# Router logits read straight from PSUM, dummy products before the first real one, and a new order of steps

## The diff under test

ScalarE's two copies of logits to `lg` are gone, with their signals. VectorE waits for TensorE's signal in their place and reads the logits from PSUM, and so does the exponential. The first router's negated maximum is made by one reduction with `negate=True`, where it was a reduction and a multiplication. The second router writes its mask by one comparison, broadcast to the three copies, where it was a comparison and a copy. GpSimd first of all sets a new tile of 128 x 512 bfloat16 to zero, and TensorE, before it waits for anything else, multiplies it with itself 14 times into slot 3's second bank; nothing reads the products. All four strings of `ORDER` are new, ScalarE's shorter by 32 digits; the steps of a sequence on an engine keep their order.

```diff
-            "xT2", "logits", "gexp", "shared_silu", "silu", "silu", "maskT", "square", "sumsT", "outsT", "time_part", "lks", "lvs",
+            "xT2", "gexp", "shared_silu", "silu", "silu", "maskT", "square", "sumsT", "outsT", "time_part", "lks", "lvs",
             "xT4", "gate_exp", *attention(2, "q", "v", "probs", "oraw", "probs", "oraw", "oT"),
-            "xT5", "lqs", "probs3", "probs3", "oT3", "xT6", "flg", "fmT", "fact"],
+            "xT5", "lqs", "probs3", "probs3", "oT3", "xT6", "fmT", "fact"],
...
@@ ORDER (first line of each engine, of 3, 7, 7 and 10) @@
     "pool":
-        "012301230123000010121010121232123333223301230123000111222333012301230001001021101231221233332233012301230001"
...
+        "012301230123000001121010121322213332323301230123000111222333012301230000011012101231221323332233012301230001"
...
     "act":
-        "010011223201330122300311021320301201132202301132300213013021213023002101010231103022123021333001233213211230"
...
+        "010011322203130122300311021320302011122320301331200213103021213023021001032110302221031330021332213112302230"
...
     "dve":
-        "021031012323012030100112132203321203130213002110031002210011023302211310233102302031230230102131012131202123"
...
+        "013201012323012031000112132202133203130213002110030122010110203302121301332102230301230203102131012113202123"
...
     "pe":
-        "001101322031201302123020310310102310123201023210123132032201301213032012030130132012132102302013211300200320"
...
+        "001102312031201302132023010310102310123201023201231120232031031321023010231030132102132102302130210301200320"
...
+        warm = stack.enter_context(nc.semaphore("warm"))
...
+        zeros = sb("zeros", [128, 512], BF16)
...
         def _(pool):
+            pool.memset(zeros[:, :], 0.0).then_inc(warm, 1)
             for j, value in enumerate([-0.5, 0.5, 1e-5, 1e-6, 1e-12, 1.0, 1.0, 1.0]):
...
-                def router():
-                    act.wait_ge(ev["gate"][s], nth(n, "gate"))
-                    act.activation(lg[s][:, :], b[s][1][:, 128:128 + NE], ACT.Copy).then_inc(ev["logits"][s], 1)
-
                 def router_exp():
                     act.wait_ge(ev["top"][s], nth(n, "top"))
-                    act.activation(pr[s][:, :], lg[s][:, :], ACT.Exp, bias=sm[s][:, 19:20],
+                    act.activation(pr[s][:, :], b[s][1][:, 128:128 + NE], ACT.Exp, bias=sm[s][:, 19:20],
                                    accum_out=sm[s][:, 20:21]).then_inc(ev["gexp"][s], 1)
 
                 def shared_silu():
...
-                def expert_logits():
-                    act.wait_ge(ev["flogits"][s], nth(n, "flogits"))
-                    act.activation(lg[s][:, 0:NF], b[s][1][:, 128:128 + NF], ACT.Copy).then_inc(ev["flg"][s], 1)
...
                 def top_logit():
-                    dve.wait_ge(ev["logits"][s], nth(n, "logits"))
-                    link(dve.tensor_reduce(sm[s][:, 16:17], lg[s][:, :], AX.X, ALU.max))
-                    dve.tensor_scalar(sm[s][:, 19:20], sm[s][:, 16:17], -1.0, None, ALU.mult).then_inc(ev["top"][s], 1)
+                    dve.wait_ge(ev["gate"][s], nth(n, "gate"))
+                    dve.tensor_reduce(sm[s][:, 19:20], b[s][1][:, 128:128 + NE], AX.X, ALU.max, negate=True)\
+                        .then_inc(ev["top"][s], 1)
...
                 def choose():
 
-                    dve.wait_ge(ev["flg"][s], nth(n, "flg"))
-                    link(dve.tensor_reduce(sm[s][:, 16:17], lg[s][:, 0:NF], AX.X, ALU.max))
-                    link(dve.tensor_scalar(sm[s][:, 19:23], lg[s][:, 0:NF], sm[s][:, 16:17], None, ALU.is_equal))
+                    dve.wait_ge(ev["flogits"][s], nth(n, "flogits"))
+                    logits = b[s][1][:, 128:128 + NF]
+                    link(dve.tensor_reduce(sm[s][:, 16:17], logits, AX.X, ALU.max))
+                    link(dve.tensor_scalar(sm[s][:, 19:23], logits, sm[s][:, 16:17], None, ALU.is_equal))
                     link(dve.scalar_tensor_tensor(sm[s][:, 24:28], sm[s][:, 19:23], -float(NE), k32("iota_up")[:, 0:NF],
                                                   ALU.mult, ALU.add))
                     link(dve.tensor_reduce(sm[s][:, 16:17], sm[s][:, 24:28], AX.X, ALU.min))
-                    link(dve.tensor_scalar(sm[s][:, 19:23], k32("iota")[:, 0:NF], sm[s][:, 16:17], None, ALU.is_equal))
                     by_part = mk[s][:, :].rearrange("p (a c) -> p a c", a=4)
-                    dve.tensor_copy(by_part[:, 0:3, 0:NF], sm[s][:, 19:23].unsqueeze(1).to_broadcast([128, 3, NF]))\
-                        .then_inc(ev["fchosen"][s], 1)
+                    dve.tensor_scalar(by_part[:, 0:3, 0:NF], k32("iota")[:, 0:NF].unsqueeze(1).to_broadcast([128, 3, NF]),
+                                      sm[s][:, 16:17], None, ALU.is_equal).then_inc(ev["fchosen"][s], 1)
 
                 def mask_x():
...
         @block.tensor
         def _(pe):
             ident = k32("ident")
+            pe.wait_ge(warm, 1)
+            for _ in range(14):
+                pe.matmul(b[SLOTS - 1][1], zeros[:, 0:128], zeros[:, :], start=True, stop=True)
```

More of the change, by code:

```diff
@@ L96 @@
     "pool":
-        "012301230123000010121010121232123333223301230123000111222333012301230001001021101231221233332233012301230001"
-        "112223330123012300000110121012321221333322330123012300011122233301230123000010120110123122132333223301230123"
-        "00112233",
+        "012301230123000001121010121322213332323301230123000111222333012301230000011012101231221323332233012301230001"
+        "112223330123012300000111012012312221333322330123012300011122233301230123000010121010123212132332323301230123"
@@ L100 @@
+        "00122133",
     "act":
-        "010011223201330122300311021320301201132202301132300213013021213023002101010231103022123021333001233213211230"
-        "223010001332111003212122033013132201332202013231203123301302100302111302221303320013201102233312210330110213"
-        "200312013122200311332002130130212130230010120101320132021203321330021332123112032203100330211101230121220330"
-        "131322103322020132312031233013201003012113202213302300132011022333121203031102132003201131220201333120201301"
@@ L105 @@
-        "302121302300210101012303120213012333002313222133112022300100233111210033121220301313212033220201321320312301"
-        "323010032101132022133023001320112203133122033011021323002011212302013132302013103021213023002101010132012302"
-        "12301233300132231233112022300103031121130203121220301313201233220201323120312330130120030211130222133323",
-    "dve":
-        "021031012323012030100112132203321203130213002110031002210011023302211310233102302031230230102131012131202123"
[L110 to L115, removed]
@@ L116 @@
-    "pe":
-        "001101322031201302123020310310102310123201023210123132032201301213032012030130132012132102302013211300200320"
[L118 to L126, removed]
@@ new lines @@
+        "010011322203130122300311021320302011122320301331200213103021213023021001032110302221031330021332213112302230"
+        "100033113211020121322003131320213322020132312031233103201032103102213032001320112203331221033011021320032011"
+        "132220330112300213013021213023001201023013012130221330012332123112302230003103211102103121322030131320213322"
+        "020132132031230312301032011302213023001320112203133212033011021320032011123202013312302013013021213020231001"
+        "012301302212301330013322213311202230100203311101203312122003113322013322020132312031230312301032101302213023"
@@ new lines @@
+        "001320112023133122033011021323002011132202013132300213103021213032021001023101320122031133003231223311202203"
+        "010303112121003312122003131322013322020132312031233013201030211320213323",
+    "dve":
+        "013201012323012031000112132202133203130213002110030122010110203302121301332102230301230203102131012113202123"
+        "031322312330231230132001132220132033012123013003112013022133002021131032220133321230312031000112132202331203"
+        "130213002110300102210012103302113021332310220302310230102131012131202123031322312330231230132001132220132033"
+        "012123013003112003122313000221311032202133321230312031000112132202133203130213002110010022310011023302121301"
+        "333201022302301230120113012311202123031322312330321231032100132220132033012120313003112003122133000221113032"
+        "220133321230312031000112132202133203130213002110023102010011203302113022133302102012332031002131012311202132"
+        "031322312330231230132001132220132033101223013003112031022133220033112233",
@@ new lines @@
+    "pe":
+        "001102312031201302132023010310102310123201023201231120232031031321023010231030132102132102302130210301200320"
+        "230110310131001202233231213123132102322023103301303213102103012121020313012130120231323202021320123213020132"
+        "301321301230132031031020312031023102130212231302303210302132012013323120132301031012031012320102320112312320"
```

(12 more changed lines are left out.)

## What the kernel has to compute

```python
x = x + attn0(ln(x))        # 16 heads of 8, causal, ALiBi bias
x = x + xattn0(ln(x), ctx)  # 16 heads of 8 over 120 context rows, then an MLP 128->256->128
x = x + moe0(ln(x))         # below
x = x + attn1(ln(x))        # 16 heads of 8, causal, values scaled by a gate
x = x + xattn1(ln(x), ctx)  # 16 heads of 64
x = x + ffn1(ln(x))         # below

# moe0: 16 experts, the two best of a softmax, used in the order of their index
scores = softmax(xt @ gate_w.T)            # [tokens, 16]
top_w, top_i = top_k(scores, 2)
...
# ffn1: 4 experts, the best one by its logit
logits = x @ W_router                      # [tokens, 4]
expert_idx = argmax(logits, axis=-1)
h = gelu(einsum('th,ehi->tei', x, W1) + b1)
y = (one_hot(expert_idx, 4) picks h) @ Wo + bo + x
y = layernorm(y) * gamma + beta
```

## Where the time went without the edit

| | us |
|---|---|
| time, median of 3 runs | 966.99 |
| time of the profiled execution | 965.93 |
| span in its trace | 964.1 |
| TensorE busy | 914.5 (95%) |
| VectorE busy | 686.6 (71%) |
| ScalarE busy | 425.3 (44%) |
| GpSimd busy | 285.6 (30%) |
| TensorE busy in the first 24 us | 13.22 |
| TensorE busy in the last 24 us | 16.48 |
| mean granted TensorE clock, whole span / last 24 us | 0.995 / 0.89 |

### One profiled run, no edit

The page is one execution under the profiler, slowest core; times in us unless marked ns, Lnnn a source line. Parts: engine busy times, 40 slices in busy tenths (PEclk is TensorE's granted clock), DMA queues, the critical chain, the costliest instruction groups (busy, mean ns, idle before and its releaser), DMA issues.

```text
span 964.1 us, 21181 instructions
## 1 busy us (share of the span) xinstructions
PE 914.5 (95%) x8704; PEld 728.0 (76%) x8704; DVE 686.6 (71%) x1992; ACT 425.3 (44%) x872; POOL 285.6 (30%) x564
## 2 busy tenths in 40 slices
PE   5989999999999999999999999999999999999996
PEld 3657875799766897589966688569996679857996
DVE  5886878665588688866468778876647867786742
ACT  1437445433244745433234583543224466444331
POOL 4112253102611225321442124511152212631015
PEclk9999999999999999999999999999999999999998
DMA  6500000000000000000000000000000000000000
GB/s 198 210 7 2 1 6 5 2 1 1 10 9 6 2 1 7 3 2 2 4 10 12 1 2 4 6 2 2 1 6 7 1 1 2 1 2 2 1 1 12
DMA packets 7856, 13.38 MB, mean 14 GB/s; under 512 B 2288, under 2 KB 6512, under 8 KB 7280
## 3 DMA queue, kind: packets, MB, share of 16 engines
q1 hardware_dynamic: 7760, 12.04, 3.7%
HBM read 10.99 MB, written 1.05 MB: 12 GB/s over the span
## 4 chain that ended last, share of the span: by engine, by line
PE 80%; DVE 7%; ACT 7%; POOL 3%; issue 2%; DMA 1%; SPq 0%; POOLq 0%; DVEq 0%; ACTq 0%
PE banks L841 12%; PE banks L824 10%; PE banks L1016 6%; PE banks L964 5%; PE banks L850 5%; PE banks L1054 5%; PE banks L916 4%; PE banks L885 4%; PE banks L1006 3%; PE banks L994 3%; ACT big L385 3%; PE banks L980 2%; PE banks L987 2%; PE banks L831 2%; DVE top L580 2%; DVE big L581 2%
## 5 line engine op out<-in xcount | busy, mean ns | idle before, releaser
L580 DVE TENSOR_REDUCE top<-banks 128x8 f32<-128x960 f32 (+1 forms) x128 | 151.9, 1186 | 55.9 <-PE banks L1006 25.9
L314 POOL TENSOR_TENSOR rstd<-mean_var,powers 128x1 f32<-128x1 f32 x128 | 24.8, 194 | 519.4 <-DVE mean_var L555 519.4
L385 ACT ACTIVATE big<-banks 120x1024 f32<-120x1024 f32 (+1 forms) x128 | 129.7, 1025 | 107.2 <-PE banks L841 107.1
L581 DVE TENSOR_TENSOR big<-banks,top 128x960 f32<-128x960 f32 (+1 forms) x128 | 152.5, 1191 | 4.4
L841 PE MATMUL banks<-const,big 128*120 128x128 f32 (+1 forms) x1024 | 136.0, 278 | 2.6 <-DVE big L581 2.3
L841 PEld LDWEIGHTS banks<-const,big 128*120 128x120 f32 (+1 forms) x1024 | 113.6, 141 | 22.5 <-issue 11.6
L824 PE MATMUL banks<-extra,q_heads 32*128 32x512 f32 (+1 forms) x384 | 108.4, 641 | 3.7 <-ACT extra L390 2.0
L315 POOL TENSOR_TENSOR rstd<-rstd,powers 128x1 f32<-128x1 f32 x128 | 72.9, 570 | 10.0
L365 ACT ACTIVATE xT<-banks 128x128 f32<-128x128 f32 x80 | 22.2, 278 | 115.7 <-PE banks L785 114.8
L916 PEld LDWEIGHTS banks<-xT,weights 128*128 128x128 f32 x512 | 67.3, 192 | 2.1
L850 PE MATMUL banks<-big,v_ones 128*32 128x128 f32 (+1 forms) x1536 | 59.0, 278 | 10.2 <-ACT big L385 9.9
(11 more groups left out here) (193 smaller groups left out, 1701.5 us busy)
## 6 DMA issues: line engine op xcount, KB each, us to landing
weights<-weights_dram SPq DMA_DIRECT2D x1, 2048.0 KB, 16.4
weights<-weights_dram SPq DMA_DIRECT2D x1, 1801.0 KB, 11.2
weights<-weights_dram SPq DMA_DIRECT2D x1, 1410.0 KB, 19.4
x_in<-x_dram SPq DMA_DIRECT2D x16, 64.0 KB, 1.7
const<-c_dram SPq DMA_DIRECT2D x2, 512.0 KB, 9.4
out_dram<-xl SPq DMA_DIRECT2D x16, 64.0 KB, 1.5
const<-c_dram SPq DMA_DIRECT2D x1, 770.0 KB, 6.5
raw_rows<-rows_dram SPq DMA_DIRECT2D x3, 256.2 KB, 6.0
```

The costliest lines, as they stand in the source:

```text
L385: act.activation(probs[s][0:keys, :], banks[s][0:keys, :], ACT.Exp, scale=scale)\
L580: link(dve.tensor_reduce(largest, sc, AX.X, ALU.max))
L581: dve.tensor_tensor(shifted[s][:, 0:8 * keys].rearrange("p (i j t) -> p i j t", i=2, j=4), sc, largest.unsqueeze(3).to_broadcast([128, 2, ...
```

## Expected

The prediction took TensorE to bound the kernel, busy for 914.5 of 964.1 us. Dummy products, routers and order summed to 967.0 - 3 - 1 - 0.5 = 962.5 us, between 956.5 and 967.5.

## Measured

The edit saved 0.78% of the run time.

The kernel after the change took 960.92 us, median of 8 runs (957.45 to 964.97), against 967.0 us before (965.27 to 969.68, 8 runs). The ratio is 0.9922, 95% interval 0.9900 to 0.9943: a gain of about 6 us.

What follows compares the result with a forecast made beforehand.

Steps and rivals of the forecast that it cites:

- the dummy products: Start of the pipeline: fourteen products in TensorE's idle time before 7.92 us raise the clock early, counted at 3 us.
- the routers: Each sequence loses a 0.18 us ScalarE copy, a VectorE step of about 0.15 us and two handovers; counted at 1 us.
- the new order: Can take from TensorE's 31 us of idle time in the middle or add to it; counted at 0.5 us, 4 either way.
- likely but not sure: Start of the pipeline: the clock raised by the dummy products stays up through TensorE's idle 1.67 us.
- the idle 1.67 us before the transpose at 12.11 us: TensorE waits for the next normalized rows, so sequence 0's faster work before 12.11 us gains nothing; about 4.5 us left.
- the 31 us of idle time in the middle: Of TensorE's about 50 us idle, about 31 us spread over the middle as waits of under 1 us.
- the drain at the end: End of the kernel: the only place where the routers' shorter wait counts, about 0.5 us.

## Afterwards

### Why the prediction was right in its number and wrong in its reasons

The prediction was 962.5 us, measured were 960.92 us, inside its range. It added up three terms: 3 us for the dummy products, 1 us for the routers, 0.5 us for the new order. Measured, the first gave nothing, the second fits, and the third gave 5 to 6 us, ten times as much. That the sum came out near was luck: one term that was too large stood in for one that was too small.

**The main cause is the new order of the very first steps.** With the old order and all else of the change the kernel took 966.2 us, with the new order and no dummy products 960.9 us. With the routers and the new order for about the first 68 us alone it took 962.9 us. Exchanging two digits of VectorE's order in the kernel before, so that sequence 1's layernorm statistics come ahead of those of sequence 2, alone took it from 967.5 to 963.9 us. VectorE no longer sits before sequence 2's load ahead of them, and TensorE's transpose of sequence 1 starts at 10.2 us, not 12.1 (11.4 to 12.3 us in the five traces with the old first steps).

**The dummy products, counted at 3 us, failed.** Alone they gave a ratio of 1.0012 (0.9987 to 1.0037), and the whole change without them ran at 960.94 us, with them at 960.92. They do raise the clock, as forecast: the first real products take 0.46 us where they took 0.77. The step that failed is the one that the prediction called likely but not sure, that the clock stays up through the wait for sequence 1. Being faster, TensorE waited 2.74 us there, not 1.67, and came out of it at a granted clock of 0.50, until close to 24 us. Even with the new order, where that wait is gone, the clock was at 0.50 from 16 to 20 us in the profiled execution, after waits of 0.92 and 0.98 us. What was gained there, 0.7 us at the third score product, drowns in executions that differ by several us.

**The order, counted at 0.5 us because "no row says which" way it goes, failed.** A row did point to it: the idle 1.67 us before the transpose at 12.11 us. The prediction read it as a bound on what the dummy products can give, and not as a wait with a cause in the strings that the diff changes. The question one step back, why sequence 1's rows came so late, leads to VectorE, idle for 3.44 us before a load, and to the string that begins "021". The prediction also looked for the order's effect in the 31 us of idle time in the middle. There it had little: behind 68 us TensorE is idle for 35.5 us before and 34.9 us after, and the new order of the later steps alone ran at a ratio of 1.0015 (0.9988 to 1.0041). The waits in the middle aren't all under 1 us either, as it had it; the longest is 1.2 us.

**The routers, counted at 1 us, fit but aren't shown.** With the routers' steps alone the ratio was 0.9981 (0.9961 to 1.0001), 1.8 us, with anything from 0 to 3.7 inside the interval. The 0.5 us that it counted of this for the drain at the end was too large. From the last router product to the end of the span it is 964.1 - 944.82 = 19.3 us before and 959.4 - 940.25 = 19.15 us after, 0.13 us less.

**Why it's 6 us, not the 2 us of the wait.** This is shown in part. The profiled spans of the kernel before and of the change without dummy products differ by 3.9 us: 3.1 us less idle time (2.05 us of it in the first 24 us, 10.8 against 8.7) and 0.8 us less busy time. The rest of the gain in the medians goes, as far as the traces tell, with how long TensorE stays at low speed. With the two digits exchanged, full speed began at 12.5 us in an execution of 961.3 us, as long as three others of the nine took; in the kernel with routers and new order, with the same work up to there, it began at about 21.9 us in an execution of 962.0 us, and three of the six executions of that kernel took 960.0 to 960.1 us. That the filled wait makes the early rise possible, and that the faster executions are those that have it, fits the times, but it wasn't tested, as only one execution of each kernel has a trace.

**What stays open.** With the new order in the first steps only, the kernel took 962.9 us; with all of it 960.9. The new order of the later steps alone gave no gain in the median, and between these two the traces differ by 0.4 us of idle time behind 68 us (35.4 and 35.0). The other 1.6 us may be later steps or the draw of slow stretches, and the intervals overlap. Runs with nearly the same mean clock (962.4 to 963.2 us at 0.996, 961.8 and 962.0 us at 0.997) put about 1 us on the later steps and leave the rest to the clock.

### What to carry to other kernels

Where a fixed order decides what an engine does next, read the start of the pipeline step by step: a step that waits for a late load holds back every ready step behind it. A wait in a row is a term of the sum in its own right when the diff touches what makes it; follow it one engine further back before it is taken as given. Dummy work on an idle TensorE raised the clock here and paid nothing, because a wait followed in which the clock fell again. Price it up to the next wait, not up to the place where the clock rose before. And where the clock differs between executions, compare executions of the same mean clock as well as medians.

### What was not expected of the hardware

In the first 20 us of the kernel before the record shows a granted clock of 1.00, yet four instructions of the score product take 2.07 us there. At a recorded 0.50 they take 2.08 us (dummy products alone, 14.73 us), and at full speed 1.13 us. So ahead of the first rise the record alone misleads, and a product's length has to be read beside it.

A low clock came without a long pause: near 54 us in the kernel before after waits of 0.66 and 0.98 us. It lasted for some 3 us in that execution and for over 12 us in one of the kernel with the old first steps and the new later ones. That second execution had another such stretch of some 7 us around 860 us, behind waits of 0.49 and 0.40 us; in the kernel after, with the same later steps, the clock reads 1.00 from 816 to 912 us. The 12 runs of the kernel with the old first steps and the new later ones lie 12 us apart, twice what the change is worth, and the mean clock falls with them from 0.996 to 0.982.
